# Cross-attention: another order of its second half on TensorE, VectorE and ScalarE

**Profiler page.** How to read it: one execution, slowest core, us unless ns; L and a number is a source line. 1 busy time by engine, 2 the same in 40 slices (tenths; PEclk the granted TensorE clock), 3 DMA queues, 4 the chain that set the end, 5 groups by cost and what they waited for, 6 DMA issues and landing times. The chain is left out here.

```text
span 584.6 us, 11873 instructions; the slowest of 8 cores (578.0 to 584.6 us)
## 1 busy us (share of the span) xinstructions
PE 521.9 (89%) x4318; PEld 443.0 (76%) x4318; DVE 480.0 (82%) x1599; ACT 367.7 (63%) x686; POOL 153.7 (26%) x172
## 2 busy tenths in 40 slices
PE   2899999999999999999878989679399999879978
PEld 1377888878888788878667878449298889779866
DVE  5668888898889988897767756689999999999860
ACT  3348888878888788878624572034972972873840
POOL 3142333333333233324051000010161071071040
PEclk9999999999999999999988896569799999979989
DMA  7332222211111122148079100000000000000000
GB/s 178 103 82 57 42 40 42 42 38 35 39 37 36 37 41 40 32 114 253 18 229 344 44 0 2 0 1 2 1 4 1 2 13 2 1 12 1 2 12 9
DMA packets 19766, 29.05 MB, mean 50 GB/s; under 512 B 6396, under 2 KB 14332, under 8 KB 19324
## 3 DMA queue, kind: packets, MB, share of 16 engines
q1 hardware_dynamic: 19708, 28.30, 18.9%
HBM read 18.72 MB, written 1.05 MB: 34 GB/s over the span
## 5 line engine op out<-in xcount | busy, mean ns | idle before, releaser
L298 PE MATMUL b_ps_s<-g_trig_r,b_uv 128*128 128x512 f32 x384 | 112.1, 400 | 0.6 <-DVE g_room L607 0.6
L534 DVE CUSTOM_DVE_ANT_0 b_sx<-b_ps_s,b_odd 128x512 f32<-128x512 f32 x128 | 83.2, 687 | 28.0 <-ACT b_odd L427 26.3
L444 ACT CAST b_pT<-b_ps_t 128x512 fp32r<-128x512 f32 x128 | 68.9, 591 | 31.0 <-PE b_ps_t L309 30.8
L571 DVE TENSOR_TENSOR b_pT<-b_ps_t,b_pT 128x512 fp32r<-128x512 f32 x128 | 81.8, 680 | 1.7 <-ACT b_pT L444 1.7
L435 ACT ACTIVATE b_probs<-b_sx,b_nmax 128x1024 f32<-128x1024 f32 x64 | 74.0, 1156 | 11.2 <-DVE b_nmax L538 10.8
L298 PEld LDWEIGHTS b_ps_s<-g_trig_r,b_uv 128*128 128x128 f32 x384 | 67.6, 189 | 12.0 <-DVE g_room L607 1.0
L324 PE MATMUL b_ps_o<-b_pT,g_vr 128*128 128x512 f32 x256 | 69.6, 396 | 1.1 <-DVE b_pT L571 0.7
L309 PE MATMUL b_ps_t<-g_ident,b_probs 128*128 128x128 f32 x512 | 66.6, 273 | 3.2 <-ACT b_probs L435 3.1
L309 PEld LDWEIGHTS b_ps_t<-g_ident,b_probs 128*128 128x128 f32 x512 | 59.3, 141 | 13.4 <-ACT b_probs L435 5.8
L1838 POOL TENSOR_TENSOR g_bench<-g_room,g_bench 128x512 f32<-128x512 f32 x28 | 39.5, 1453 | 105.8 <-ACT g_bench L1683 105.5
L1563 PE MATMUL f_ps_h<-g_xrT,g_dn 128*128 128x128 f32 x512 | 58.9, 276 | 2.3 <-ACT g_room L1675 2.3
(11 more groups left out here) (234 smaller groups left out, 890.0 us busy)
## 6 DMA issues: line engine op xcount, KB each, us to landing
g_ks<-g_room SPq DMA_DIRECT2D x64, 64.0 KB, 2.4
g_dn<-in_f_dnT_dram SPq DMA_DIRECT2D x1, 4096.0 KB, 16.6
g_up<-in_f_up_dram SPq DMA_DIRECT2D x1, 4096.0 KB, 28.4
g_qv<-g_km SPq DMA_DIRECT2D x64, 32.0 KB
g_bench<-in_f_wqT_dram SPq DMA_DIRECT2D x1, 2048.0 KB, 9.5
a_x<-in_x_dram SPq DMA_DIRECT2D x4, 256.0 KB, 4.8
g_qu<-g_xrT SPq DMA_DIRECT2D x32, 32.0 KB, 2.0
g_qu<-g_x SPq DMA_DIRECT2D x32, 32.0 KB, 2.0
```

Of the source, the lines that this page charges most:

```text
L298: nc.tensor.matmul(ps_s[:, s % 2, w, :], uv[:, u, pu, w, q], trig_r[:, pt, w, :], start=(n == 0), stop=False)
L444: nc.scalar.copy(pT[:, h % 2, 0, 4 * g:4 * g + 4, i * P:(i + 1) * P], ps_t[:, g, :].rearrange("p (j n) -> p j n", j=4)).then_inc(hi_done, 1)
L534: nc.vector.tensor_tensor_reduce(out=sx[:, s % 2, n * PAIRS:(n + 1) * PAIRS], in0=ps_s[:, s % 2, 0, :], in1=odd[:, s % 2, :], scale=1.0, s ...
L571: nc.vector.tensor_tensor(pT[:, h % 2, 1, at[0], at[1]], ps_t[:, g, :].rearrange("p (j n) -> p j n", j=4), pT[:, h % 2, 0, at[0], at[1]].b ...
```

**Old kernel.**

| what | value |
|---|---|
| times of 3 runs, us | 584.9, 587.66, 628.85 |
| median, us | 587.66 |
| the profiled execution, time | 586.37 us |
| its span (slowest core) | 584.6 us |
| spans of the 8 cores | 578.0 to 584.6 us |
| busy share of the span | TensorE 89%, weight loads 76%, VectorE 82%, ScalarE 63%, GpSimd 26% |
| the stretch that the change touches | about 324 to 384 us of the span |

**Reference program.**

```python
# cross-attention; x is [4, 1024, 256], y the context [4, 77, 256], 16 heads of 16
q = layernorm_per_head(layernorm(x) @ Wq.T + bq) * scale
k, v = split(y @ Wkv.T + bkv); k = layernorm_per_head(k)
attn = where(mask, einsum('bihd,bjhd->bhij', q, k), -inf)
p = softmax(attn)
x = x + einsum('bhij,bjhd->bihd', p, v) @ Wo.T + bo
# experts: 8 heads, two sets of 64 keys each
inv = rsqrt(mean(x * x) + eps); x_norm = layernorm(x) * inv * norm_w
sim = einsum('bthpd,hkpd->pbthk', x_norm @ wq, keys)
s1, i1 = top_k(sim[0], 16); s2, i2 = top_k(sim[1], 16)
final_scores, pk = top_k(s1[..., None] + s2[..., None, :], 16)
# ... gather of experts, gelu, weighted sum
```

**Modification.** The calls stand in another order on three engines; no instruction is added or taken away. `softmax` on VectorE loses its second part, the maximum and its subtraction, which becomes `less_maximum` and for tile 3 comes after the first result. `context` on TensorE takes a range of groups and waits for the copy of each group instead of for all four; tile 1's context is cut into two halves. On TensorE the output product of tile 1 comes before the context of tile 2, and that of tile 2 before the context of tile 3. On VectorE the positions of the best keys are taken in other portions, and each `norm_result` follows its `result`. On ScalarE one copy of tile 2's transposes comes before the copies of the key scores, and the load of the square-root table after them.

```diff
--- before.py
+++ after.py
@@ -1048,6 +1048,9 @@
                                                    ps_s[:, g, 0:G * S2].rearrange("p (h s) -> p h s", s=S2),
                                                    bias[:, 0:1, :].to_broadcast([P, G, S2]), ALU.add)
                 last.then_inc(sc_used, 1)
+
+            def less_maximum(i):
+                u = i % 2
                 dve.wait_ge(sc_used, i + 1)
                 nc.vector.tensor_reduce(pm[:, u, :], sc[:, u, :, :], AX_X, ALU.max).then_inc(sm_max, 1)
                 dve.wait_ge(sm_max, i + 1)
@@ -1095,37 +1098,43 @@
             query_affine(2)
             query_norm(3)
             softmax(0)
+            less_maximum(0)
             query_affine(3)
             softmax(1)
+            less_maximum(1)
             softmax(2)
+            less_maximum(2)
             context(0)
             copy_cT(0)
+            softmax(3)
             result(0)
             norm_result(0)
-            softmax(3)
+            less_maximum(3)
+
             context(1)
-
             dve.wait_ge(sim_copied, 2)
             nc.vector.memset(carrier[:, :], 0.0)
             then(best_keys(nc, top, sim))
             copy_cT(1)
-            positions_of_best(nc, top, topi, sim, range(8))
+            positions_of_best(nc, top, topi, sim, range(2))
+            positions_of_best(nc, top, topi, sim, range(2, 6))
             result(1)
+            norm_result(1)
+            positions_of_best(nc, top, topi, sim, range(6, 12))
             context(2)
-            positions_of_best(nc, top, topi, sim, range(8, 12))
-            norm_result(1)
+            positions_of_best(nc, top, topi, sim, range(12, 14))
             copy_cT(2)
-            then(positions_of_best(nc, top, topi, sim, range(12, GS)))
+            then(positions_of_best(nc, top, topi, sim, range(14, GS)))
+            result(2)
+            norm_result(2)
             then(next_keys(nc, top, sim))
-            result(2)
             context(3)
             then(positions_of_next(nc, top, topi, sim))
             copy_cT(3)
-            norm_result(2)
             then(pair_sums(nc, top, cand))
             result(3)
+            norm_result(3)
             then(best_sums(nc, cand, val))
-            norm_result(3)
 
         @block.scalar
         def _(act):
@@ -1218,14 +1227,15 @@
             nc.scalar.activation(spare[:, 2:3], w["eps2"][:, 0:1], ACT.Sqrt)
             deviation(0, r_var, r_sd)
             nc.scalar.activation(spare[:, 0:1], w["eps2"][:, 0:1], ACT.Exp)
+            copy_pT(2, range(2))
             weigh(0)
-            copy_pT(2, range(2))
             exp(3)
-            nc.scalar.activation(spare[:, 3:4], w["eps2"][:, 0:1], ACT.Sqrt)
+            copy_pT(2, range(2, 3))
             for hf in range(2):
                 act.wait_ge(sim_ready, hf + 1)
                 nc.scalar.copy(sim[:, hf * FH:(hf + 1) * FH, :].rearrange("p g k -> p (g k)"), ps_s[:, hf, :]).then_inc(sim_copied, 1)
-            copy_pT(2, range(2, NG))
+            copy_pT(2, range(3, NG))
+            nc.scalar.activation(spare[:, 3:4], w["eps2"][:, 0:1], ACT.Sqrt)
             copy_pT(3, range(1))
             deviation(1, r_var, r_sd)
             copy_pT(3, range(1, NG))
@@ -1344,15 +1354,17 @@
                         mm = nc.tensor.transpose(ps_t[0:S2, g % 2, h * P:(h + 1) * P], sc[:, u, g * G + h, :], ident[:, :])
                     mm.then_inc(pT_ready, 1)
 
-            def context(i):
+            def context(i, groups):
                 u = i % 2
-                pe.wait_ge(pT_copied, (i + 1) * NG)
-                if 1 <= i < QTILES - 1:
+                if 1 <= i < QTILES - 1 and 0 in groups:
 
                     pe.wait_ge(cx_ready, i)
-                for h in range(H):
+                for h in range(groups[0] * G, (groups[-1] + 1) * G):
+                    if h % G == 0:
+                        pe.wait_ge(pT_copied, i * NG + h // G + 1)
                     mm = nc.tensor.matmul(ctx_bank(i)[:, h * HV:(h + 1) * HV], pT[0:S2, u, h, :], v_sb[0:S2, h, :], start=True, stop=True)
-                mm.then_inc(av_ready, 1)
+                if NG - 1 in groups:
+                    mm.then_inc(av_ready, 1)
 
             def out_t(i):
                 u = i % 2
@@ -1423,26 +1435,28 @@
             scores(2)
 
             pe.wait_ge(km_copied, KM_CHUNKS)
-            context(0)
+            context(0, range(NG))
             transposes(1, range(NG))
             out_t(0)
             scores(3)
             out(0)
-            context(1)
+            context(1, range(2))
+            transposes(2, range(2))
             norm_transposes(0)
-            transposes(2, range(2))
+            context(1, range(2, NG))
             key_scores()
+            out_t(1)
             transposes(2, range(2, NG))
-            out_t(1)
-            context(2)
             out(1)
-            transposes(3, range(NG))
+            context(2, range(NG))
+            transposes(3, range(2))
             norm_transposes(1)
             out_t(2)
-            context(3)
+            transposes(3, range(2, NG))
             out(2)
+            context(3, range(NG))
+            norm_transposes(2)
             out_t(3)
-            norm_transposes(2)
             out(3)
             norm_transposes(3)
```

**Forecast.** VectorE's chain was taken to carry the stage, with 13.2 us of waits to gain. About 12 us of new idleness against 8.7 us, less 0.8 us, gave near +2 us: from near 586.4 to 588.0 us, range 581.5 to 593.0.

**After the run.** The edit cost 1.4% of the run time.

| | before | changed |
|---|---|---|
| median time of 10 runs, us | 585.06 | 593.96 |
| ratio | 1 | 1.0144, interval 1.0126 to 1.0162 |
| the profiled execution, time and span, us | 586.37 and 584.6 | 593.67 and 591.9 |
| spans of the 8 cores, us | 578.0 to 584.6 | 585.5 to 591.9 |
| the experts' block begins on VectorE, slowest core | 384.32 | 391.21 |

What follows compares the result with a forecast made beforehand.

Steps and rivals of the forecast that it cites:

- the chain: Second half of cross-attention: TensorE waits for tile 1's copied context, delaying tile 2's context, tile 3's transposes and tile 1's deviation.
- the context of tile 2 would start at about 356 us: On TensorE: it waits for tile 1's context, copied after the best keys near 354 us; about 356 instead of 350.99 us.
- the deviation of tile 1 would come at 363.8 us: On ScalarE, behind a copy of tile 3's transposes: 356 + 6.4 + 0.8 + 0.6 = about 363.8 us.
- VectorE would idle 6 us for it: VectorE, normalising tile 1 before positions 6 to 11, idles from 357.5 us: 6 us against 3.73 before.
- 2.3 and 1.4 us: Third and fourth terms of the idleness forecast after 350 us, 1.4 + 6 + 2.3 + 1.4 + 1; given without explanation.
- 12 us of new idleness: Idleness forecast after 350 us in the changed kernel: 1.4 + 6 + 2.3 + 1.4 + 1 = about 12 us.
- 8.7 us of old: Idleness after 350 us in the kernel before: 3.73 + 3.15 + 1.78 = 8.7 us, set against the new.
- four waits of 13.2 us: VectorE's three waits for the output product and one for the key scores: 13.2 us, 2.2% of the span, all the possible gain.
- a higher clock: TensorE: if the pieces keep full clock, three products shorten by 2.5 us each; stage ends 3 us earlier, at 583.5 us.
- 0.8 us won by the earlier fourth softmax: Ahead of the best keys: the fourth softmax starts before the first output, so its tail comes 0.8 us earlier.
- 1.4 us lost by the later copy of the key scores: On ScalarE: copies wait for later transposes, starting near 350.3 instead of 348.9 us; the best keys follow.

**Why the prediction was wrong.**

The forecast was 588.0 us, 2 us slower; the kernel took 593.96 us, 8.4 us slower by the ratio, outside the range of 581.5 to 593.0. The direction and the chain were right; the size was about a quarter of what came. Below, "the stretch" is the time on one core from VectorE's first instruction of the best keys (line 799) to its first of the experts' block. On the mean of the cores the change made it 5.4 us longer (31.8 to 37.3) and made it begin 2.1 us later.

**The main cause.** On TensorE the output product of tile 1 now stands ahead of the context of tile 2. Its operand is copied by VectorE only after the best keys, so TensorE idles 3.9 us, the context starts at 357.7 instead of 351.0 us, and its 6.85 us at the lower clock stand in front of the transposes of tile 3. ScalarE copies those ahead of the deviation of tile 1, and VectorE now wants that deviation before its next positions: it idles 7.28 us. With that pair put back alone the kernel took 586.5 us and the stretch 29.5 us, 7.8 us less than with the whole change; with only the deviation moved ahead of the copy the kernel took 587.2 us. The two gains overlap, since both cut the same chain. The pair alone, put into the kernel before, lengthened the stretch by 2.1 us. Two things differ from the changed kernel. The pair held the context of tile 2 back by 2.8 us there and by 5.5 us in the changed kernel, and there VectorE had other work to take before it needed the deviation. With only VectorE's normalising of tile 1 moved back behind six positions and the divide, the changed kernel took 591.4 us and the stretch was 3.1 us shorter.

**The steps that held.** The prediction said that the context of tile 2 would start at about 356 us, that the deviation of tile 1 would come at 363.8 us and that VectorE would idle 6 us for it; measured were 357.7, 366.1 and 7.3 us on the slowest core, whose best keys began 3.2 us later than the slowest core's before. Two terms of its sum that it did not name, 2.3 and 1.4 us, are the size of the two waits for the later output products as measured, 2.3 and 1.4 us.

**The step that failed most: the idle time of the kernel before.** The prediction set its 12 us of new idleness against 8.7 us of old, three waits for the output product read from core 0. On that core the lower clock fell on the context of tile 2 (6.45 us). On five of the eight cores that context took about 4 us, and the same three waits made 4.5 us on core 2. VectorE's idle time in the whole stretch was 7.5 to 8.0 us on these five, against 11.7 on core 0. After the change it is 14.2 to 15.3 us on seven cores. In this measure core 0 lost 3.7 us and the five cores lost 4.5 to 8 us (from 30.1 to 30.7 us, to 35.0 to 38.0): the change took away the cases in which the clock had been high. The new idleness was set too low as well: behind the begin of the best keys it was forecast at 10.7 us (6 + 2.3 + 1.4 + 1), and the waits there made 14.2 us on the slowest core, with 7.3 us for the deviation instead of 6 and 2.5 us for the last context instead of 1.

**The sum.** The prediction's own terms, 12.1 less 8.7 less 0.8 us, give 2.6 us and not "near 2". It called four waits of 13.2 us all that there was to gain; VectorE also waited 3.4 us there for the transposed context, which has no bearing on the loss.

**The clock was weighed on the wrong side.** The prediction named a higher clock as the strongest way to a faster kernel. The opposite came: from 356 us to the end of the stage the granted clock was 0.50 on seven cores, and the last context also took 6.85 us on them. Before, it was 0.82 to 0.86 from 350 to 365 us on core 2. With seven unread products in TensorE's idle time the clock stayed at its higher level up to about 359 us on one of its slowest cores, the output product took 1.13 instead of 2.07 us there and the context 4.81 instead of 6.85, and the kernel took 590.7 us. So the idle time ahead of the output product costs twice, as a wait and by the lower of the two levels (1.2 instead of 2.4 GHz) behind it. The Trainium skill, page "TensorE: Matmul & The Clock Gate", section "HAM oscillation — how this bites in real kernels", says that waits between bursts of products bring the array back to half rate so that the next burst starts slow. The trace agrees on four cores, with a wait for VectorE in place of one for a transfer: 3.9 us idle, then 0.50 from the first product. On three cores the output product still took 1.13 us after the same wait, and only the context behind it was slow (6.7 us). A wait is also not the only thing that comes before the lower level: with the context put back ahead, the output product took 2.08 us on three cores after 0.4 us idle.

**The terms ahead of the best keys.** The prediction counted 0.8 us won by the earlier fourth softmax and 1.4 us lost by the later copy of the key scores. From the start of tile 0's context to the best keys it was 22.0 to 22.5 us before (20.7 on one core) and 24.2 to 24.4 us after, 2.2 us more on the mean. The softmax's 0.8 us were worth nothing: behind the fourth exponential ScalarE stood idle 4.36 us for the transposes that it now copies ahead of the key scores. Putting only the copies of the key scores first gave 1.6 us of that back and the kernel took 592.0 us. What the change did for ScalarE there, the table load of 1.28 us taken out from between, won nothing on most cores: in the kernel before, core 2, the load ended at 347.2 us and the second copy still waited for the key scores until 348.35. On core 0 the key scores were done at 348.2 us, and the copies began only behind the load, at 348.92, so there the load did cost time. The Trainium skill, page "ScalarE: Activation LUTs", section "What ACT_TABLE_LOAD costs", gives about 1283 ns for the load; the trace agrees with 1.28 us.

**What stays open.** How much of the lower clock of the last context is due to the pair and how much to the last output being put ahead of that context was not run apart. With the gap filled that context still took 6.85 us on four of the eight cores.

**What to carry to other kernels.**

Moving a small product ahead of a large one pays only if its operand is ready. Here TensorE stood idle 3.9 us for a copy that VectorE took only after 2 us of other work, and the large product, which had filled that gap at no cost, came behind it. An engine that takes its instructions in order passes such a delay on through every later call, so the orders of all engines are read together. The same exchange of two calls cost 2.1 us where it delayed the context by 2.8 us and VectorE had other work before the dependent call; it cost 7.8 us where it delayed the context by 5.5 us and VectorE had none. Where the clock depends on what came before, look at all cores before pricing an idle time; the slowest one may be the one that was already paying.

**What the runs showed of the hardware that was not expected.**

Seven products that nobody reads, 3.2 us of work put into an idle gap of 3.9 us on TensorE, made the kernel about 3 us faster (593.96 to 590.66 us, medians). The same 32 instructions of a context took 3.64 us, 6.85 us, or something between, by the level of the clock. In the kernel before, cores of one execution differed by up to 4.3 us in one stretch (30.1 to 34.4 us) with the same instructions, and VectorE's waits in it were for TensorE and not for transfers. The clock also fell while TensorE was fully busy: in the changed kernel's slowest core the context of tile 0 began at 328.78 us at the higher level, and from 332 us the granted clock was 0.50 with no idle time between.
